# GpSimd's B and C products by pairs of units in a bidirectional Mamba block

## The chip, the cores and the metric

The kernel runs on one core of a Trainium2 chip. The metric is the time of one execution on the device in microseconds (us), the median of several runs. All tensors are float32.

## The reference

The input is a batch of 4 sequences of 1024 tokens with 128 features. A Mamba block runs over each sequence forward, and with other weights backward; both outputs and the input are summed and normalised, then comes a small feed-forward layer with quantised weights and a last layer norm. Cut to what matters here (for one direction):

```python
x, z = split(h @ W_in.T)                       # 256 channels each
x = silu(causal_conv(x))
dt, Bm, Cm = split(x @ Wx.T)                   # 64, 16 and 16 columns
dt = softplus(dt @ Wdt.T + bdt)
dA  = exp(dt[..., None] * A)                   # channels x 16 states
dBx = (dt * x)[..., None] * Bm[:, :, None, :]
def step(hc, inp):
    dA_t, dBx_t, C_t = inp
    hc = dA_t * hc + dBx_t                     # the scan over tokens
    return hc, einsum('bdn,bn->bd', hc, C_t)
y = (ys + x * D) * silu(z)
out = y @ W_out.T
x = layernorm(x + out_fwd + flip(out_rev))     # then the feed-forward layer, and a layer norm
```

The costly part is what stands for each channel, state and token: the factor dA, the term dBx (the **B product**), the scan, and the product of the scanned state with C (the **C product**), summed over states.

## The kernel before

**Groups.** A batch is worked in four groups s = 0 to 3: forward first half, forward second half, backward second half, backward first half, each over 512 tokens. There are 4 batches, so 16 groups. Groups s=1 and s=3 start their scans from states that s=0 and s=2 left (the carry).

**Units.** A group has 256 channels x 16 states = 4096 rows of 512 tokens. They are cut into 16 units of 2 x 128 rows; a unit is 128 partitions x 1024 columns. Units 0 to 7 are of the first 128 channels, units 8 to 15 of the others. `quad_of` says which four states (quad 0 to 3) a unit has: two neighbouring units always share a quad. `STATE_QUADS` gives the order of the quads, `slot_of` which of four spread rows r = 0 to 3 of dt and dt*x a unit reads (r = 0 and 1 for even and odd units of the first eight, 2 and 3 for the others).

**Engines.** Each engine runs an order written out by hand, with semaphores. Its loop has a step n = 0 to 15 for each unit of a group, and tables at the top of the file say at which step an engine does other work (`LATER_STAGES`, `CLOSING`, `TOKENS_TAKEN` and so on).
- ScalarE makes the factors (line 836, `EXPS_AFTER` says how far ahead), and makes the terms of the units of quad 3 by tokens: it multiplies transposed dt*x by columns of B (line 761), half of it at steps 0 to 4 of the group itself, after TensorE's `take_tokens` at step 0 (line 1414). Those are the token units 6, 7, 10 and 11. In s=0 and s=2 it also keeps the last state of each unit (line 776).
- GpSimd makes the B products of the other 12 units (line 582) into `ring`, a ring of 10 units, `B_AHEAD` = 4 units ahead of its own step, and the C products of the units in `POOL_C` (line 592) into `ch`, a ring of 4 units. At step 7 it makes the step product dt*x of the next group (line 604, called dtx below). In s=3, and in s=0 after the first, it makes the small numbers of a layer norm at step 6 (`both_norms`, lines 612 to 620).
- VectorE scans (line 1102, two halves of a unit), makes the C products that GpSimd doesn't, two neighbours in one instruction where it has both (line 1022) and else singly (line 1010), gates the output (line 1033) and prepares the norms.
- TensorE broadcasts C into PSUM for VectorE's C products (line 1353), adds two units of `ch` into the group's sum at each odd step, three units behind (`add_units`, line 1362), and does the projections and convolutions.
- SyncE issues the DMAs: spread rows (`load_step`, line 449: four copies of 256 KB for each r, rows 0 and 1 as soon as dtx is done, rows 2 and 3 when the units 14 and 15 of the group before are through), B and C rows (`load_bc`, line 462), and the stores.

**What waits for what around the change.** A B product waits for its spread row (at the first unit of a row), its B row, and for the slot in the ring, that is for the C product ten units earlier. A C product waits for the unit's scan and for a free place in `ch`. `add_units` waits for the C products of both units. A scan waits for its factor and its term. TensorE and ScalarE work in order, so what is behind a waiting instruction waits too: on TensorE the order around the end of a group is `add_units` of units 12 and 13 (step 15), then `take_tokens` (step 0 of the next group); on ScalarE the first token products (end of step 0) stand ahead of the factors of unit 1 (step 1), and normalising (step 8) ahead of the factors of unit 9.

Of the kernel before, what the change touches and what calls it, by code (L numbers as in the profile page):

```python
# [5 lines left out]
BATCH, SEQ, MODEL = 4, 1024, 128  # L6
# [21 lines left out]
LATER_STAGES = {"copy x_dbl": 0, "u0": 1, "u1": 2, "take u0": 2, "take u1": 3, "softplus": 5, "dtx": 7}  # L28
# [17 lines left out]
B_AHEAD = 4  # L46
# [15 lines left out]
NPC = sum(len(units) for units in POOL_C)  # L62
NVC = NG * UNITS - NPC
# [83 lines left out]

def vector_c(b, s, n=0):

    return NVC * b + sum(UNITS - len(POOL_C[i]) for i in range(s)) + sum(m not in POOL_C[s] for m in range(n))  # L150


def for_vector(s, n):

    return n not in POOL_C[s] or n ^ 1 not in POOL_C[s]


def c_banks(b, s, n=0):

    whole = sum(for_vector(i, m) for i in range(NG) for m in range(0, UNITS, 2))  # L160
    return (whole * b + sum(for_vector(i, m) for i in range(s) for m in range(0, UNITS, 2))
            + sum(for_vector(s, m) for m in range(0, n, 2)))


def joined(s, n):

    return n not in POOL_C[s] and n ^ 1 not in POOL_C[s]


def pool_c(b, s, n=0):  # L170

    return NPC * b + sum(len(POOL_C[i]) for i in range(s)) + sum(m in POOL_C[s] for m in range(n))


def build(nc, h, w_in, w_out, conv_w_f, conv_b_f, wx_f, wdt_f, bdt_f, alog_f, d_f,
# [10 lines left out]
    with ExitStack() as ctx:  # L186
# [154 lines left out]
        def wait_c_product(eng, b, s, n):  # L341

            if n in POOL_C[s]:
# [45 lines left out]
        def _(sp):  # L389
# [108 lines left out]
            def batch(b, first, last):  # L498
                for s in range(NG):
# [40 lines left out]
            load_bc(0, 0, 0)  # L540
# [3 lines left out]
            for k in range(1, B_QUADS):  # L544
                load_bc(0, 0, k)
# [16 lines left out]
        def _(pool):  # L562
# [10 lines left out]
            def times_b(b, s, n):  # L573
# [71 lines left out]
            for n in range(B_AHEAD):  # L645
                times_b(0, 0, n)
# [11 lines left out]
            batches(pool, batch)  # L658
            last_norms()
# [945 lines left out]
```

## Time and profile before

| | before |
|---|---|
| median of 3 runs (lowest, highest) | 877.95 us (875.75, 879.01) |
| span of the profiled execution, first to last instruction | 873.9 us |
| VectorE busy | 795.5 us (91%) |
| GpSimd busy | 794.5 us (91%) |
| ScalarE busy | 653.4 us (75%) |
| TensorE busy | 639.8 us (73%) |
| DMA, mean rate over the span | 124 GB/s |

The profile is of one execution of its own; its span is 4.05 us under the median of the runs, and what lies around the span isn't in it. Busy time is the time in which an engine works on an instruction; a wait for a semaphore isn't busy. In the timelines a line is a run of like instructions: start, time, engine, line of the kernel, operation, what it writes and reads, how many; in brackets at its end stands the idle time just before it, with what ended it.

### The profile page before, as it was taken

The numbers are of one execution on the slowest core, as the hardware profiler recorded it, in microseconds if no ns is written. First come the engines' busy times: TensorE is split into PE (matmuls) and PEld (weight loads), VectorE is DVE, ScalarE is ACT, GpSimd is POOL, SyncE is SP. The second block draws the span as 40 slices with busy tenths as digits, with TensorE's granted clock in tenths as the row PEclk, the third lists the DMA queues.
The fourth block names the chain that finished last, engine by engine and source line by source line (L and its number), as shares of the span: only waits on it lengthen the run. The fifth ranks groups of instructions, "written<-read, shape, count | busy, mean of one in ns | idle before, by whom it ended". The sixth has DMA issues, their size and how long they took to land. (4 is left out here: it accounts for less than half of the span.)

```text
span 873.9 us, 9782 instructions
## 1 busy us (share of the span) xinstructions
PE 639.8 (73%) x2650; PEld 260.7 (30%) x2650; DVE 795.5 (91%) x816; ACT 653.4 (75%) x1147; POOL 794.5 (91%) x391
## 2 busy tenths in 40 slices
PE   8578785967769596877769686877769686657584
PEld 4233231423324132323324132323324132123223
DVE  2368999999989999999999999999999999999966
ACT  3577786877987786977888786977888786965614
POOL 0397999999998999999999999999999999999925
PEclk9869798979899897989989897989989898877778
DMA  3895655574685566485585556485574656476003
GB/s 66 170 197 97 145 110 113 109 169 89 145 172 105 116 119 145 83 173 115 123 180 106 128 113 141 88 162 131 121 169 85 138 102 142 99 161 197 28 0 97
DMA packets 82103, 108.11 MB, mean 124 GB/s; under 512 B 43649, under 2 KB 56961, under 8 KB 81793
## 3 DMA queue, kind: packets, MB, share of 16 engines
q1 hardware_dynamic: 82048, 107.49, 57.7%
q8 instruction: 22, 0.36, 0.2%
q14 instruction: 33, 0.26, 0.1%
HBM read 33.80 MB, written 6.55 MB: 46 GB/s over the span
## 5 line engine op out<-in xcount | busy, mean ns | idle before, releaser
L582 POOL TENSOR_TENSOR ring<-step_rep,bc_rep 128x1024 f32<-128x1024 f32 x192 | 452.0, 2374 | 14.3 <-DMA step_rep<-step 11.4
L836 ACT ACTIVATE da_ps<-step_rep,neg_a 128x512 f32<-128x512 f32 x384 | 257.3, 691 | 89.3 <-DVE ring L1102 88.8
L592 POOL TENSOR_TENSOR ch<-ring,bc_rep 128x1024 f32<-128x1024 f32 x120 | 284.3, 2371 | 12.8 <-DVE ring L1102 12.0
L1362 PE MATMUL y_ps<-ch,stack 128*32 128x512 f32 x1024 | 162.7, 711 | 105.1 <-POOL ch L592 70.4
L1102 DVE TENSOR_TENSOR_SCAN ring<-da_ps,ring 128x512 f32<-128x512 f32 x192 | 220.3, 1201 | 20.8 <-ACT da_ps L836 10.7
L1102 DVE TENSOR_TENSOR_SCAN ring<-da_ps,carry,ring 128x512 f32<-128x512 f32 x192 | 232.2, 1261 | 3.3 <-ACT da_ps L836 3.3
L761 ACT ACTIVATE dbx_tok<-c_ps,b_cols 128x256 f32<-128x256 f32 x256 | 111.2, 491 | 34.4 <-PE c_ps L1414 30.1
L1022 DVE TENSOR_TENSOR ch<-ring,c_ps 128x2048 f32<-128x2048 f32 x56 | 126.5, 2259 | 0.0
L1353 PE MATMUL c_ps<-x_dbl,select 128*128 128x512 f32 x160 | 101.0, 718 | 31.3 <-DVE ch L1022 23.7
L1301 PE MATMUL pre<-h_t,w_conv 128*128 128x512 f32 x248 | 113.8, 601 | 3.8 <-ACT xs L713 2.7
L1426 PE MATMUL da_ps<-ident,dbx_tok 128*128 128x128 f32 x512 | 76.1, 283 | 26.4 <-DVE ring L1102 25.1
L836 ACT ACTIVATE ring<-step_rep,neg_a 128x512 f32<-128x512 f32 x128 | 83.9, 715 | 0.2
L1102 DVE TENSOR_TENSOR_SCAN ring<-ring,da_ps 128x512 f32<-128x512 f32 x64 | 73.0, 1198 | 11.7 <-ACT ring L836 6.5
L1362 PEld LDWEIGHTS y_ps<-ch,stack 128*32 128x32 f32 x1024 | 23.0, 116 | 199.8 <-POOL ch L592 114.4
L1102 DVE TENSOR_TENSOR_SCAN ring<-ring,carry,da_ps 128x512 f32<-128x512 f32 x64 | 77.0, 1257 | 4.6 <-ACT ring L836 2.9
L1426 PEld LDWEIGHTS da_ps<-ident,dbx_tok 128*128 128x128 f32 x512 | 58.0, 144 | 77.0 <-issue 76.6
L1301 PEld LDWEIGHTS pre<-h_t,w_conv 128*128 128x128 f32 x248 | 44.9, 189 | 70.1 <-issue 52.6
L1344 PE MATMUL pre<-x_dbl,wdt_t 128*128 128x512 f32 x62 | 42.8, 780 | 18.2 <-ACT u L733 14.9
L1353 PEld LDWEIGHTS c_ps<-x_dbl,select 128*128 128x128 f32 x160 | 29.6, 219 | 78.6 <-issue 37.6
L1379 PE MATMUL y_ps<-xs,diag_d 128*128 128x512 f32 x64 | 33.5, 638 | 6.7 <-DVE silu_z L1033 6.7
L604 POOL TENSOR_TENSOR step<-step,xs 128x1024 f32<-128x1024 f32 x15 | 35.5, 2367 | 0.3
L1414 PE MATMUL c_ps<-ident,step 128*128 128x128 f32 x128 | 26.1, 340 | 7.6 <-ACT dbx_tok L761 7.6
(188 smaller groups left out, 606.8 us busy)
## 6 DMA issues: line engine op xcount, KB each, us to landing
step_rep<-step SPq DMA_DIRECT2D x256, 256.0 KB, 5.4
bc_rep<-bc_rows SPq DMA_DIRECT2D x96, 256.0 KB, 5.0
h_res<-in_L_attn_hidden_states SPq DMA_DIRECT2D x4, 512.0 KB, 6.3
x_rows<-xn SPq DMA_DIRECT2D x7, 256.0 KB, 5.8
h_in<-in_L_attn_hidden_states SPq DMA_DIRECT2D x3, 512.0 KB, 6.9
xn_rows<-xhat SPq DMA_DIRECT2D x6, 256.0 KB, 2.0
bc_rep<-x_rows SPq DMA_DIRECT2D x1, 1536.0 KB, 9.3
step_rep<-xn_rows SPq DMA_DIRECT2D x1, 1536.0 KB, 6.6
```

Source lines behind the costliest of these rows:

```text
L582: nc.gpsimd.tensor_tensor(ring[:, i % RING], dtx_rep[:, r], b_rep[:, s % 2, k, :].unsqueeze(1).to_broadcast([P, 2, CHUNK]), ALU.mult).then ...
L592: nc.gpsimd.tensor_tensor(ch[:, n % CH_RING], ring[:, unit(b, s, n) % RING], c_rep[:, s % 2, k, :].unsqueeze(1).to_broadcast([P, 2, CHUNK] ...
L604: nc.gpsimd.tensor_tensor(dtx, dt, xs[:, s % 2], ALU.mult).then_inc(dtx_ready, 1)
L761: nc.scalar.activation(dbx_tok[k][:, 2 * f + t, :, i // NEAR, :, i % NEAR], c_ps[:, 1, t * INNER:(t + 1) * INNER].rearrange("p (a d) -> p ...
L836: nc.scalar.activation(bank, dt_rep[:, r, e, :], ACT.Exp, scale=neg_a[:, half_of(unit), 2 * (unit % 2) + e, g, k:k + 1]).then_inc(da_ready, 1)
L1022: nc.vector.tensor_tensor(ch[:, n % CH_RING:n % CH_RING + 2].rearrange("p u e t -> p (u e) t"), ring[:, i:i + 2].rearrange("p u e t -> p ( ...
L1102: nc.vector.tensor_tensor_scan(in_scan_order(slot, s), in_scan_order(factor, s), in_scan_order(term, s), initial, ALU.mult, ALU.add).then_ ...
L1301: ins = nc.tensor.matmul(bank, w_conv[:, g, k, a * P:(a + 1) * P], h_t[:, at:at + CHUNK], start=k == 0, stop=k == TAPS - 1)
L1344: nc.tensor.matmul(bank, wdt_t[:, GROUPS[s][0], a, :], x_dbl[:, s % 2, :], start=True, stop=True).then_inc(u_ps, 1)
L1353: nc.tensor.matmul(c_ps[:, 0, :], select[:, quad_of(s, n), :], x_dbl[:, s % 2, :], start=True, stop=True).then_inc(c_ps_ready, 1)
L1362: ins = nc.tensor.matmul(y_ps[column_block(m, e), half_of(m), :], stack[:], ch[:, m % CH_RING, e, :], start=False, stop=place_of(m) == STA ...
L1426: ins = nc.tensor.transpose(da_ps[:, half % DA_BANKS, t * P:(t + 1) * P], dbx_tok[quad_of(s, n)][:, t, at].rearrange("p h d l -> p (h d l) ...
```

## The change

GpSimd's B products are made for two neighbouring units in one instruction of 128 x 2048 columns (only units 0 and 1 of the very first group stay single), six units ahead instead of four, at even steps. Its C products are by pairs too: in every group pairs (0,1), (4,5), (8,9) and (12,13) are GpSimd's and the other four pairs VectorE's, so that a group has 8 and 8; before, GpSimd had 7 or 8 single units in a pattern for each group. In the last group GpSimd also makes unit 14's C product, alone. The product dtx moves from step 7 to step 6, where it now comes ahead of the norms of the same step. In the first half of the units the quads come in the order 0, 2, 1 instead of 0, 1, 2, and SyncE loads B and C rows in that order.

```diff
-LATER_STAGES = {"copy x_dbl": 0, "u0": 1, "u1": 2, "take u0": 2, "take u1": 3, "softplus": 5, "dtx": 7}
+LATER_STAGES = {"copy x_dbl": 0, "u0": 1, "u1": 2, "take u0": 2, "take u1": 3, "softplus": 5, "dtx": 6}
...
-B_AHEAD = 4
+PAIRS_AHEAD = 3
...
-STATE_QUADS = (((0, 1, 2, 3), (0, 3, 1, 2)),) * NG
+STATE_QUADS = (((0, 2, 1, 3), (0, 3, 1, 2)),) * NG
...
+BC_ORDER = (0, 2, 1)
...
-POOL_C = ((0, 1, 3, 8, 9, 12, 13),
-          (0, 2, 4, 5, 8, 9, 12, 13),
-          (0, 1, 4, 5, 9, 12, 13),
-          (0, 1, 4, 5, 8, 9, 12, 14))
...
+POOL_C = (0, 1, 4, 5, 8, 9, 12, 13)
+LAST_POOL_C = (0, 1, 4, 5, 8, 9, 12, 13, 14)
...
-                        for k in range(B_QUADS):
+                        for k in BC_ORDER:
                             load_bc(*nxt, k)
...
+            def times_b_pair(b, s, n):
 
                 group, r, k = NG * b + s, slot_of(n), quad_of(s, n)
                 if place_of(n) == 0:
                     pool.wait_ge(step_in[r], 2 * FAR * 16 * (group + 1))
+                    pool.wait_ge(step_in[r + 1], 2 * FAR * 16 * (group + 1))
                 if half_of(n) == 0:
                     pool.wait_ge(bc_in[s % 2][k], FAR * 16 * (group // 2 + 1))
                 i = unit(b, s, n)
                 wait_slot(pool, i)
...
+                wait_slot(pool, i + 1)
+                nc.gpsimd.tensor_tensor(ring[:, i % RING:i % RING + 2].rearrange("p u e t -> p (u e) t"),
+                                        dtx_rep[:, r:r + 2].rearrange("p u e t -> p (u e) t"),
+                                        b_rep[:, s % 2, k, :].unsqueeze(1).to_broadcast([P, 4, CHUNK]),
+                                        ALU.mult).then_inc(dbx_ready, 2)
...
+            def times_c_pair(b, s, n):
+
+                group, k = NG * b + s, quad_of(s, n)
+                pool.wait_ge(bc_in[s % 2][k], FAR * 16 * (group // 2 + 1))
+                pool.wait_ge(scanned, 2 * (UNITS * group + n + 2))
+                if not (group == 0 and n < CH_RING):
+                    pool.wait_ge(summed, UNITS * group + n - CH_RING + 2)
+                i = unit(b, s, n) % RING
+                nc.gpsimd.tensor_tensor(ch[:, n % CH_RING:n % CH_RING + 2].rearrange("p u e t -> p (u e) t"),
+                                        ring[:, i:i + 2].rearrange("p u e t -> p (u e) t"),
+                                        c_rep[:, s % 2, k, :].unsqueeze(1).to_broadcast([P, 4, CHUNK]),
+                                        ALU.mult).then_inc(ch_pool, 2)
...
-                    for n in range(UNITS):
-                        if n - 1 in POOL_C[s]:
-                            times_c(b, s, n - 1)
-                        if n + B_AHEAD < UNITS:
-                            if not by_token(s, n + B_AHEAD):
-                                times_b(b, s, n + B_AHEAD)
-                        elif not (last and s == NG - 1):
-                            times_b(*following(b, s), n + B_AHEAD - UNITS)
+                    for n in range(0, UNITS, 2):
+                        if n and by_pool(b, s, n - 2):
+                            times_c_pair(b, s, n - 2)
+                        ahead = n + 2 * PAIRS_AHEAD
+                        if ahead >= UNITS:
+                            if not (last and s == NG - 1):
+                                times_b_pair(*following(b, s), ahead - UNITS)
+                        elif not by_token(s, ahead):
+                            times_b_pair(b, s, ahead)
                         if n == LATER_STAGES["dtx"] and not (last and s == NG - 1):
                             times_step(*following(b, s))
                         if s == NG - 1 or (s == 0 and not first):
...
-            for n in range(B_AHEAD):
-                times_b(0, 0, n)
+            first_times_b(0)
+            first_times_b(1)
+            for n in range(2, 2 * PAIRS_AHEAD, 2):
+                times_b_pair(0, 0, n)
...
             batches(pool, batch)
+            times_c(BATCH - 1, NG - 1, UNITS - 2)
             last_norms()
...
-                            if joined(*prev[1:]):
-                                if prev[2] % 2:
-                                    times_c_pair(prev[0], prev[1], prev[2] - 1)
-                            elif prev[2] not in POOL_C[prev[1]]:
-                                times_c(*prev)
+                            if prev[2] % 2 and joined(*prev) and not by_pool(*prev):
+                                times_c_pair(prev[0], prev[1], prev[2] - 1)
```

`by_pool(b, s, n)` says whether a unit's C product is GpSimd's; the functions that count products for the semaphores (`pool_c`, `vector_c`, `c_banks`) follow it.

## Rows read from the trace of the kernel before

**Rows 1.** Stretch table: busy us (instructions) of each engine, clock, DMA share, GB/s.
```profile
550.00:600.00 50.00, 37.97 (x157) 14.71 (x156) 49.29 (x41) 41.56 (x77) 50.00 (x23) 0.93 0.64 133
```

**Rows 2.** VectorE's timeline: unit 5 in groups 1, 9, 10, 15; unit 1 (545.94).
```profile
111.12 2.45 DVE L1102 TENSOR_TENSOR_SCAN ring<-da_ps,carry,ring 128x512 f32<-128x512 f32 x2
...
509.38 2.45 DVE L1102 TENSOR_TENSOR_SCAN ring<-da_ps,carry,ring 128x512 f32<-128x512 f32 x2
...
545.94 9.10 DVE L1102 TENSOR_TENSOR_SCAN ring<-da_ps,ring 128x512 f32<-128x512 f32 x8 [0.85 <-ACT da_ps L836]
...
557.14 2.33 DVE L1102 TENSOR_TENSOR_SCAN ring<-da_ps,ring 128x512 f32<-128x512 f32 x2
...
802.83 2.45 DVE L1102 TENSOR_TENSOR_SCAN ring<-da_ps,carry,ring 128x512 f32<-128x512 f32 x2
```

**Rows 3.** GpSimd's timeline, group s=1 of batch 2: units 5, dtx, 13.
```profile
513.81 2.39 POOL L592 TENSOR_TENSOR ch<-ring,bc_rep 128x1024 f32<-128x1024 f32 x1
516.13 2.38 POOL L604 TENSOR_TENSOR step<-step,xs 128x1024 f32<-128x1024 f32 x1
...
539.31 2.38 POOL L592 TENSOR_TENSOR ch<-ring,bc_rep 128x1024 f32<-128x1024 f32 x1
```

**Rows 4.** TensorE's timeline at the start of group s=2 of batch 2.
```profile
541.83 1.93 PE L1362 MATMUL y_ps<-ch,stack 128*32 128x512 f32 x8 [4.36 <-POOL ch L592]
543.70 1.12 PE L1414 MATMUL c_ps<-ident,step 128*128 128x128 f32 x4
```

**Rows 5.** ScalarE's timeline at the same place.
```profile
544.85 0.49 ACT L761 ACTIVATE dbx_tok<-c_ps,b_cols 128x256 f32<-128x256 f32 x1 [2.93 <-PE c_ps L1414]
```

**Rows 6.** Waits: who for whom, us in total, times, longest.
```profile
ACT dbx_tok L761 <- PE c_ps L1414: 30.1, 12, 3.1
```

**Rows 7.** GpSimd's groups by shape: busy us, mean ns; idle before, releasers.
```profile
L582 POOL TENSOR_TENSOR ring<-step_rep,bc_rep 128x1024 f32<-128x1024 f32 x192 | 452.0, 2374 | 14.3 <-DMA step_rep<-step 11.4 <-DMA bc_rep<-bc_rows 2.9
L592 POOL TENSOR_TENSOR ch<-ring,bc_rep 128x1024 f32<-128x1024 f32 x120 | 284.3, 2371 | 12.8 <-DVE ring L1102 12.0 <-PE y_ps L1362 0.4 <-issue 0.3
...
L644 POOL TENSOR_TENSOR step<-step,xs 128x512 f32<-128x512 f32 x1 | 1.3, 1270 | 13.7 <-ACT step L893 13.7
```

**Rows 8.** VectorE's groups by shape.
```profile
L1102 DVE TENSOR_TENSOR_SCAN ring<-da_ps,carry,ring 128x512 f32<-128x512 f32 x192 | 232.2, 1261 | 3.3 <-ACT da_ps L836 3.3
L1102 DVE TENSOR_TENSOR_SCAN ring<-da_ps,ring 128x512 f32<-128x512 f32 x192 | 220.3, 1201 | 20.8 <-ACT da_ps L836 10.7 <-POOL ring L582 9.1 <-ACT ring L836 0.9
L1022 DVE TENSOR_TENSOR ch<-ring,c_ps 128x2048 f32<-128x2048 f32 x56 | 126.5, 2259 | 0.0
...
L1033 DVE TENSOR_TENSOR silu_z<-y_ps,silu_z 128x1024 f32<-128x1024 f32 x7 | 8.4, 1196 | 0.0
...
L1076 DVE TENSOR_REDUCE part_max<-xhat 128x1 f32<-128x512 f32 x6 | 3.9, 658 | 0.0
```

**Rows 9.** SyncE's issues of rows 0 and 1 after that dtx: first and last.
```profile
518.53 2.33 SPq L449 DMA_DIRECT2D step_rep<-step  x3
...
523.58 2.71 SPq L449 DMA_DIRECT2D step_rep<-step  x3
```

**Rows 10.** Stretch table by microseconds, as in rows 1: the copies end.
```profile
530.00:531.00 1.00, 0.93 (x3) 0.10 (x1) 1.00 (x2) 1.00 (x3) 1.00 (x2) 1.00 0.31 107
531.00:532.00 1.00, 0.00 (x0) 0.00 (x0) 1.00 (x2) 1.00 (x3) 1.00 (x1) 1.00 0.00 0
```

**Rows 11.** Accesses of the spread rows: time from issue to landing.
```profile
DMA to landing us min/median/max: 3.7/5.4/7.4
```

**Rows 12.** GpSimd's timeline, norms in group s=3 of batch 2.
```profile
611.92 0.24 POOL L612 TENSOR_SCALAR spread_of<-mv 128x4 f32<-128x4 f32 x1 [0.57 <-DVE mv L1066]
...
614.57 0.20 POOL L620 TENSOR_TENSOR bias<-rstd,neg_mean 128x8 f32<-128x8 f32 x1
```

**Rows 13.** ScalarE's timeline there: normalising, factors of unit 12.
```profile
614.80 1.65 ACT L788 ACTIVATE xhat<-resid,bias,rstd 128x128 f32<-128x128 f32 x4 [1.08 <-POOL bias L620]
...
626.08 1.30 ACT L836 ACTIVATE da_ps<-step_rep,neg_a 128x512 f32<-128x512 f32 x2
```

More of the change, by code:

```diff
@@ L56 @@
 FIRST_TOKENS_SCALED = (((3,), (0, 1)), ((3,), (2, 3)))
-POOL_C = ((0, 1, 3, 8, 9, 12, 13),
-          (0, 2, 4, 5, 8, 9, 12, 13),
-          (0, 1, 4, 5, 9, 12, 13),
-          (0, 1, 4, 5, 8, 9, 12, 14))
-NPC = sum(len(units) for units in POOL_C)
-NVC = NG * UNITS - NPC
+POOL_C = (0, 1, 4, 5, 8, 9, 12, 13)
+LAST_POOL_C = (0, 1, 4, 5, 8, 9, 12, 13, 14)
 LN1_EPS, LN2_EPS, QUANT_EPS, QB = 1e-5, 1e-3, 1e-5, 128.0
@@ L145, in last_of_slot, with by_pool, pool_c, for_vector @@
     return (r // 2) * (UNITS // DT) + 6 + r % 2
-def vector_c(b, s, n=0):
-    return NVC * b + sum(UNITS - len(POOL_C[i]) for i in range(s)) + sum(m not in POOL_C[s] for m in range(n))
-def for_vector(s, n):
-    return n not in POOL_C[s] or n ^ 1 not in POOL_C[s]
-def c_banks(b, s, n=0):
[L160 to L172, printed above, removed]
+def by_pool(b, s, n):
+    return n in (LAST_POOL_C if (b, s) == (BATCH - 1, NG - 1) else POOL_C)
+C_UNITS = tuple((b, s, n) for b in range(BATCH) for s in range(NG) for n in range(UNITS))
+def pool_c(b, s, n=0):
+    return sum(by_pool(*u) for u in C_UNITS if u < (b, s, n))
+def vector_c(b, s, n=0):
+    return sum(not by_pool(*u) for u in C_UNITS if u < (b, s, n))
+def for_vector(b, s, n):
+    return not by_pool(b, s, n) or not by_pool(b, s, n ^ 1)
+def joined(b, s, n):
+    return by_pool(b, s, n) == by_pool(b, s, n ^ 1)
+def c_banks(b, s, n=0):
+    return sum(for_vector(*u) for u in C_UNITS if u < (b, s, n) and u[2] % 2 == 0)
 def build(nc, h, w_in, w_out, conv_w_f, conv_b_f, wx_f, wdt_f, bdt_f, alog_f, d_f,
@@ L341, in wait_c_product @@
         def wait_c_product(eng, b, s, n):
-            if n in POOL_C[s]:
+            if by_pool(b, s, n):
                 eng.wait_ge(ch_pool, pool_c(b, s, n) + 1)
@@ L539, in _ @@
             store_rows(0, 0)
-            load_bc(0, 0, 0)
+            load_bc(0, 0, BC_ORDER[0])
             load_step(0, 0, 0)
@@ L543, in _ @@
             load_b_cols(0, 0)
-            for k in range(1, B_QUADS):
+            for k in BC_ORDER[1:]:
                 load_bc(0, 0, k)
@@ L571, in _, with first_times_b @@
             pool.wait_ge(half_ready, 1)
-            def times_b(b, s, n):
+            def first_times_b(n):
+                pool.wait_ge(step_in[n], 2 * FAR * 16)
+                pool.wait_ge(bc_in[0][0], FAR * 16)
+                nc.gpsimd.tensor_tensor(ring[:, n], dtx_rep[:, n],
+                                        b_rep[:, 0, 0, :].unsqueeze(1).to_broadcast([P, 2, CHUNK]),
+                                        ALU.mult).then_inc(dbx_ready, 1)
+            def times_b_pair(b, s, n):
                 group, r, k = NG * b + s, slot_of(n), quad_of(s, n)
@@ L589, in times_c @@
                 pool.wait_ge(scanned, 2 * (UNITS * group + n + 1))
-                if not (group == 0 and n < CH_RING):
-                    pool.wait_ge(summed, UNITS * group + n - CH_RING + 1)
+                pool.wait_ge(summed, UNITS * group + n - CH_RING + 1)
                 nc.gpsimd.tensor_tensor(ch[:, n % CH_RING], ring[:, unit(b, s, n) % RING],
@@ L1007, in times_c @@
                 dve.wait_ge(scanned, 2 * (UNITS * group + n + 1))
-                if not (group == 0 and n < CH_RING):
-                    dve.wait_ge(summed, UNITS * group + n - CH_RING + 1)
+                dve.wait_ge(summed, UNITS * group + n - CH_RING + 1)
                 nc.vector.tensor_tensor(ch[:, n % CH_RING], ring[:, unit(b, s, n) % RING],
@@ L1139, in _ @@
             batches(dve, batch)
[L1140 to L1143 removed]
+            times_c(BATCH - 1, NG - 1, UNITS - 1)
             gate_half(BATCH - 1, 1)
@@ L1451, in batch @@
                     for n in range(UNITS):
-                        if n % 2 and for_vector(s, n):
+                        if n % 2 and for_vector(b, s, n):
                             broadcast_c(b, s, n - 1)
@@ L1551, in _ @@
             last_output_half(1)
-            pe.wait_ge(ch_vector, NVC * BATCH)
+            pe.wait_ge(ch_vector, vector_c(BATCH, 0))
             pe.wait_ge(scanned, 2 * UNITS * NG * BATCH)
```

7 lines of the change are left out of this document (removed).

## The prediction, made before the change was built

> **What bounds the kernel now.** I read the stretch table first: in the middle of the run GpSimd is busy for all 50.00 us of a 50 us stretch and VectorE for 49.3 [rows 1]. Shares alone would let either be the limit, so I followed one turn of the group loop through the four engines' timelines. I mark time by the end of unit 5's two scans. From group s=1 to s=2 of batch 2 the mark moves from 511.83 (509.38 + 2.45) to 559.47 [rows 2]: 47.64 us. This is how it adds up. Unit 5's C product starts on GpSimd at 513.81, that is 1.98 after the mark, and the step product dtx ends at 518.51, 6.68 after it [rows 3]. Ten more products follow without a gap, the last of them unit 13's C product, which ends at 541.69, after 23.18 [rows 3]. TensorE waited 4.36 for exactly that product, added units 12 and 13, and only then transposed the tokens [rows 4]; ScalarE waited 2.93 for the transposition and made unit 1's factors of the next group behind it [rows 5]; VectorE waited 0.85 for those and began unit 1 at 545.94 [rows 2]. From the C product's end to unit 1 that is 4.25. Five scanned units and one C pair later the next mark comes: 13.5. The sum, 6.68 + 23.18 + 4.25 + 13.53, is the 47.64 measured. So this is a **loop through all engines**, and only the 1.98 in it is slack. The list of waits has ScalarE's wait for that transposition 12 times, 30.1 us in all [rows 6]. What a change puts between the mark and unit 13's C product lengthens every turn once it exceeds 1.98.
>
> **Price of a pair.** A product of 512 columns took 1.270 (one record), one of 1024 took 2.374 [rows 7]: 1.104 per 512 columns and 0.166 fixed. Estimate for 2048: 0.166 + 4 x 1.104 = 4.58. Neighbours start 2.32 apart (513.81 to 516.13 [rows 3]), 0.05 less than they last, so pairs start 4.53 apart where two singles take 4.64. Ends: 4.64 if nothing fixed is saved, 4.47 if all 0.166 is. I take 4.53, which treats the pair as the singles are treated. The Trainium skill (GPSIMD Engine Reference, section 3.1) gives 4497 ns for a float product of 2048 columns, while the line through the rows gives 4580; by its figure the whole sum below would come to about 976 in place of 981.
>
> **GpSimd's work** hardly changes. Per group it had 12 B, on average 7.5 C products and dtx: 20.5 x 2.32 = 47.6. Now it has ten pairs and dtx: 45.3 + 2.36 = 47.7. The eighth C product eats what pairing saves. **VectorE** gives up 0.5 units a group and its singles: of 56 pairs [rows 8] and 24 singles (136 units by the lists in the code), 63 pairs and one single are left. A pair takes 2.26 and the next instruction starts some 0.08 before its end, so some 10 us leave VectorE over the run, in a loop that does not wait for its work alone.
>
> **The order on GpSimd** is what counts. Written out, a group is now: C01, B89, C45, B12-13, dtx of the next group, (norms), B14-15, C89, next B01, next B23, C12-13, next B45. Three steps change the loop.
> 1. C45 waits for both units, so it starts at the mark and takes a whole pair; B12-13 now stands ahead of dtx, which moved from step 7 to step 6. Mark to end of dtx: 0.1 + 2 x 4.53 + 2.36 = 11.5. Before it was 6.68.
> 2. Dtx starts the eight copies of the spread rows 0 and 1. SyncE issued them from 518.53 on, the last three from 523.58 to 526.29 [rows 9]; the DMA engines were still busy in the microsecond from 530 and idle in the next [rows 10]. So both rows are there 11.9 after dtx ended (518.51). The time from issue to landing was 3.7 to 7.4, median 5.4 [rows 11]; the last issue starts at about 525.7, which bounds it between 10.9 and 14.6, the latter far from the traffic seen; I keep 10.9 to 12.6 (the median). Before, next B0 needed only row 0 and came after six products (13.9). Now next B01 needs both rows after only two pairs (9.06). GpSimd stands for about 2.9, and C12-13 is queued behind it: dtx to start of next B01 is 12.0 with the wake-up. SyncE's later loads stand behind the same eight issues but are wanted later.
> 3. Next B01, next B23, C12-13: 2 x 4.53 + 4.58 = 13.64.
> Then 4.25 to unit 1 and 13.43 to the next mark (5 x 2.25 + 2.18). **Sum for s=1 to s=2: 11.5 + 12.0 + 13.64 + 4.25 + 13.43 = 54.85**, against 47.64. No cover is left: VectorE's own work in such a group (16 x 2.25 + 4 x 2.18 = 44.7) is shorter, so it waits for unit 1's factors. From s=2 to s=3 the scans take a carry, 2.36 a unit instead of 2.25 (1.261 against 1.201 a half [rows 8], each half starting 0.08 before the last one ends), and a gate lies in it (1.20 long, 1.12 to the next start [rows 8]): 56.5.
>
> **Groups with a layer norm** (s=3, and s=0 after the first). The norms stand behind dtx now; before, they stood ahead of it and behind unit 6 alone. They ran from 611.92 to 614.77, 2.85 [rows 12]; ScalarE waited 1.08 for them, and made unit 12's factors at 626.08 + 0.7, 12.05 after it started to normalise at 614.80 [rows 13]. Now normalising starts 11.5 + 2.85 + 0.1 = 14.45 after the mark, and unit 12 at 26.5. From there: units 12 to 15, a C pair, the 0.6 of the maximum [rows 8], units 0 to 5, two C pairs, a gate where there is one: 31.2 from s=3 to s=0, 30.3 from s=0 to s=1. Turns: **57.7 and 56.8**. The wait for the rows is hidden there: norms, B14-15 and C89 take over 12.
>
> **Sum.** From the mark of group 1 (111.12 + 2.45 = 113.57) to that of the last group (802.83 + 2.45 = 805.28) [rows 2] there are 14 turns, 691.7 us. Now: 4 x 54.85 + 4 x 56.5 + 3 x 57.7 + 3 x 56.8 = 788.9, so 97.2 more. The ends are smaller: in group 0 the first pair comes 2.2 later than a single (4.53 - 2.32) and the longer way to dtx is partly hidden by its slow start, which I bound by 0 and the 7.2 of a full turn and put at 2.9; in the last group there is no dtx, but C14 is on GpSimd behind C12-13 and the final sum waits for it, at most a pair's end and a single more, put at 2.6. Span 873.9 + 102.7 = 976.6. The median of the runs, 877.95, is 4.05 above the span; with that, **981 us**. Bounds of this case: five pair starts a turn at 4.47 or 4.64 are 3 less or 6 more over the run; landing at 10.9 or 12.6 is 9 less or 5 more; some 10 each way for the two ends of the run. 955 to 1003.
>
> **Rivals.** (a) The loop is open at one place: the token chain is not what holds unit 1, as VectorE waited there only 0.85. Then GpSimd's row with the DMA wait, 10 x 4.53 + 2.36 + 2.9 = 50.6, sets the eight turns without norms, and the norms the other six: 748 against 691.7, 940 us with the ends. For it: little slack is visible only at one wait; against: the measured turn closes to a hundredth. (b) ScalarE's late norms are absorbed too: six turns at 51.0, 711, about 900. (c) **Faster**: only GpSimd's rate counts, as its 50.00 in 50 suggests. The mechanism is the fixed part of its products: turns of 47.7, and 50.5 with norms, are 685, 7 less: 871, or 863 with the whole 0.166 saved. It decides only if both rows land within 9.06 of dtx's end, and in the rows they take 11.9. (d) A pair costs two singles, so that nothing is saved: 987, inside the forecast's range.
>
> **Chances.** Forecast with (d) 0.62; (a) 0.10; (b) 0.10; within 0.5% (what a measurement of this kernel can tell from no change) 0.05; (c) 0.13. Slower in all 0.82. The range 890 to 1003 takes in the forecast, (a) and (b), 0.82.
>
> **What would show it.** The pair's row: mean near 4580 ns. On GpSimd's timeline a wait of about 2.9 for the copies ahead of next B01 in s=1 and s=2, and waits for scans ahead of C01 and C45. On VectorE waits near 9 for ScalarE at unit 1 in s=2 and s=3, and 6 or 7 at units 9 to 12 in s=3 and s=0. VectorE and GpSimd both near 80% busy. I am wrong if the copies land within two pairs, if a pair is far below 4.4, or if unit 1 starts with no wait for the tokens.

## The result, and the profile after

| | before | after |
|---|---|---|
| median of 4 runs each (lowest, highest) | 878.48 us (875.75, 879.09) | 1003.81 us (1000.02, 1004.18) |
| ratio, 95% interval | | 1.143 (1.140 to 1.147) |
| span of the profiled execution | 873.9 us | 1002.3 us |
| GpSimd busy | 794.5 us | 793.2 us |
| VectorE busy | 795.5 us | 787.1 us |
| TensorE busy | 639.8 us | 663.8 us |

The change costs 125 us. The forecast was 981 us with a range of 890 to 1003; the time lies 0.8 above the end of the range. The direction and the mechanism held; one term was too small in eight turns, and another in six.

Short names, as in the prediction: C45 is the C product of units 4 and 5, next B01 the B product of units 0 and 1 of the next group.

First the page of the kernel after: the busy line, two lines of the costliest groups and, from the list of waits (who for whom, us in total, times, longest us), those between engines that grew most, with the wait ahead of a B product that stands for the copies.

```profile
PE 663.8 (66%) x2618; PEld 273.8 (27%) x2618; DVE 787.1 (79%) x800; ACT 654.2 (65%) x1147; POOL 793.2 (79%) x241
...
L595 POOL TENSOR_TENSOR ring<-step_rep,bc_rep 128x2048 f32<-128x2048 f32 x95 | 430.3, 4537 | 41.7 <-issue 30.6
L618 POOL TENSOR_TENSOR ch<-ring,bc_rep 128x2048 f32<-128x2048 f32 x64 | 289.6, 4525 | 106.7 <-DVE ring L1132 95.5
```

```profile
PE y_ps L1386 <- POOL ch L618: 160.9, 27, 13.5
DVE ring L1132 <- ACT da_ps L867: 109.3, 24, 8.6
...
ACT dbx_tok L792 <- PE c_ps L1438: 103.6, 15, 12.6
POOL ch L618 <- DVE ring L1132: 95.5, 41, 8.5
...
ACT xhat L819 <- POOL bias L647: 44.4, 7, 8.6
...
POOL ring L595 <- issue: 30.6, 7, 4.6
```

GpSimd does the same work (793.2 against 794.5 us) in a span 128 us longer. Of the engines only TensorE works noticeably longer, by 24 us; everybody waits in a ring: VectorE for ScalarE, ScalarE for TensorE, TensorE for GpSimd, GpSimd for VectorE. ScalarE's wait for the transposed tokens was 30.1 in [rows 6] and is 103.6. A pair takes 4537 ns (B) and 4525 ns (C), where the line through [rows 7] gave 4580; it saves some 0.2 us on two singles. The Trainium skill (GPSIMD Engine Reference, section 3.1) gives 4497 ns for an elementwise add of 2048 float columns, a figure that the prediction used for a product; the two groups of products here lie 40 and 28 above it.

Now the same turn as in [rows 2 to 5], from s=1 to s=2 of batch 2. GpSimd's timeline (start, time, engine, line, operation, count; idle time ahead of it in brackets):

```profile
584.00 4.54 POOL L618 TENSOR_TENSOR ch<-ring,bc_rep 128x2048 f32<-128x2048 f32 x1 [2.74 <-DVE ring L1132]
588.49 4.56 POOL L595 TENSOR_TENSOR ring<-step_rep,bc_rep 128x2048 f32<-128x2048 f32 x1
592.98 2.38 POOL L631 TENSOR_TENSOR step<-step,xs 128x1024 f32<-128x1024 f32 x1
595.32 4.55 POOL L595 TENSOR_TENSOR ring<-step_rep,bc_rep 128x2048 f32<-128x2048 f32 x1
599.81 4.53 POOL L618 TENSOR_TENSOR ch<-ring,bc_rep 128x2048 f32<-128x2048 f32 x1
608.44 9.00 POOL L595 TENSOR_TENSOR ring<-step_rep,bc_rep 128x2048 f32<-128x2048 f32 x2 [4.10 <-issue]
617.40 4.49 POOL L618 TENSOR_TENSOR ch<-ring,bc_rep 128x2048 f32<-128x2048 f32 x1
```

VectorE's, TensorE's and ScalarE's timelines of the same turn, the first with both marks:

```profile
581.32 2.45 DVE L1132 TENSOR_TENSOR_SCAN ring<-da_ps,carry,ring 128x512 f32<-128x512 f32 x2
...
626.15 9.08 DVE L1132 TENSOR_TENSOR_SCAN ring<-da_ps,ring 128x512 f32<-128x512 f32 x8 [8.56 <-ACT da_ps L867]
...
637.32 2.33 DVE L1132 TENSOR_TENSOR_SCAN ring<-da_ps,ring 128x512 f32<-128x512 f32 x2
```

```profile
622.04 1.94 PE L1386 MATMUL y_ps<-ch,stack 128*32 128x512 f32 x8 [10.87 <-POOL ch L618]
623.91 1.12 PE L1438 MATMUL c_ps<-ident,step 128*128 128x128 f32 x4
```

```profile
625.06 0.49 ACT L792 ACTIVATE dbx_tok<-c_ps,b_cols 128x256 f32<-128x256 f32 x1 [11.20 <-PE c_ps L1438]
```

The marks are 583.77 and 639.65: the turn takes 55.88 where it took 47.64. Its parts beside the forecast:

| part of the turn s=1 to s=2 | forecast | measured |
|---|---|---|
| mark to end of dtx (595.36) | 11.5 | 11.59 |
| end of dtx to start of next B01 (608.44) | 12.0 | **13.08** |
| B01, B23, C12-13 (end 621.89) | 13.64 | 13.45 |
| C12-13 to unit 1 (626.15) | 4.25 | 4.26 |
| unit 1 to the next mark | 13.43 | 13.50 |

The wait of 4.10 ahead of 608.44 stands under "issue". What it is for is shown by experiment 1, and by the landing of the last copy 0.2 us before its end, further down.

### The profile page after: what moved, and what is told of

Same layout as the page of the kernel before. It is cut to its first block, busy times and chain, and to the rows that moved or that the text cites. A ratio compares the mean times of both kernels' runs of the same rounds, so it can differ in the third digit from the quotient of the medians.

```text
span 1002.3 us, 9596 instructions
## 1 busy us (share of the span) xinstructions
PE 663.8 (66%) x2618; PEld 273.8 (27%) x2618; DVE 787.1 (79%) x800; ACT 654.2 (65%) x1147; POOL 793.2 (79%) x241
## 3 DMA queue, kind: packets, MB, share of 16 engines
HBM read 33.80 MB, written 6.55 MB: 40 GB/s over the span
## 4 chain that ended last, share of the span: by engine, by line
DVE 23%; PE 23%; issue 20%; POOL 19%; ACT 8%; SPq 4%; DMA 2%; POOLq 0%; DVEq 0%; ACTq 0%
DVE ring L1132 17%; POOL ring L595 9%; PE pre L1325 7%; POOL ch L618 6%; PE y_ps L1386 5%; DVE ch L1052 4%; SPq L452 4%; ACT da_ps L867 3%; PE da_ps L1450 2%; POOL step L631 2%; PE y_ps L1403 1%; PE c_ps L1438 1%; DMA step_rep<-step 1%; ACT dbx_tok L792 1%; PE c_ps L1377 1%
## 5 line engine op out<-in xcount | busy, mean ns | idle before, releaser
L595 POOL TENSOR_TENSOR ring<-step_rep,bc_rep 128x2048 f32<-128x2048 f32 x95 | 430.3, 4537 | 41.7 <-issue 30.6
L618 POOL TENSOR_TENSOR ch<-ring,bc_rep 128x2048 f32<-128x2048 f32 x64 | 289.6, 4525 | 106.7 <-DVE ring L1132 95.5
L1386 PE MATMUL y_ps<-ch,stack 128*32 128x512 f32 x1024 | 170.8, 745 | 172.0 <-POOL ch L618 160.9
L792 ACT ACTIVATE dbx_tok<-c_ps,b_cols 128x256 f32<-128x256 f32 x256 | 110.9, 488 | 108.3 <-PE c_ps L1438 103.6
L1325 PE MATMUL pre<-h_t,w_conv 128*128 128x512 f32 x248 | 130.3, 674 | 38.1 <-ACT xs L744 37.2
L1052 DVE TENSOR_TENSOR ch<-ring,c_ps 128x2048 f32<-128x2048 f32 x63 | 142.4, 2260 | 0.0
L1450 PE MATMUL da_ps<-ident,dbx_tok 128*128 128x128 f32 x512 | 83.4, 304 | 51.8 <-DVE ring L1132 51.4
L1450 PEld LDWEIGHTS da_ps<-ident,dbx_tok 128*128 128x128 f32 x512 | 64.0, 156 | 105.1 <-issue 105.1
L1325 PEld LDWEIGHTS pre<-h_t,w_conv 128*128 128x128 f32 x248 | 51.1, 215 | 114.9 <-issue 64.0
L1377 PE MATMUL c_ps<-x_dbl,select 128*128 128x512 f32 x128 | 75.0, 670 | 0.0
L819 ACT ACTIVATE xhat<-resid,bias,rstd 128x128 f32<-128x128 f32 x28 | 11.5, 482 | 44.4 <-POOL bias L647 44.4
```

The source lines that it names most:

```text
L595: nc.gpsimd.tensor_tensor(ring[:, i % RING:i % RING + 2].rearrange("p u e t -> p (u e) t"), dtx_rep[:, r:r + 2].rearrange("p u e t -> p (u ...
L618: nc.gpsimd.tensor_tensor(ch[:, n % CH_RING:n % CH_RING + 2].rearrange("p u e t -> p (u e) t"), ring[:, i:i + 2].rearrange("p u e t -> p ( ...
L792: nc.scalar.activation(dbx_tok[k][:, 2 * f + t, :, i // NEAR, :, i % NEAR], c_ps[:, 1, t * INNER:(t + 1) * INNER].rearrange("p (a d) -> p ...
L1052: nc.vector.tensor_tensor(ch[:, n % CH_RING:n % CH_RING + 2].rearrange("p u e t -> p (u e) t"), ring[:, i:i + 2].rearrange("p u e t -> p ( ...
L1325: ins = nc.tensor.matmul(bank, w_conv[:, g, k, a * P:(a + 1) * P], h_t[:, at:at + CHUNK], start=k == 0, stop=k == TAPS - 1)
L1377: nc.tensor.matmul(c_ps[:, 0, :], select[:, quad_of(s, n), :], x_dbl[:, s % 2, :], start=True, stop=True).then_inc(c_ps_ready, 1)
```

## The experiments

**Theory**: the order on GpSimd makes the loss, through the loop. C45, B12-13 and dtx stand between the mark and the start of the copies; then GpSimd stands still for the copies with C12-13 queued behind that wait; C12-13 holds TensorE, and so the tokens, ScalarE and unit 1. **Rivals**: the wide instruction itself; the loop is open at unit 1; the eighth C product. Experiments 1 to 6 are the changed kernel with one edit, 7 is the kernel before with one edit, 8 to 10 are the changed kernel with several. Beside experiments 1, 3, 4 and 6 the kernel before took 880.94 us, beside 2, 5, 7 and 8 876.86, beside 9 and 10 876.98. The times of 1 to 7 are of a single execution and have no interval, so differences of a few microseconds are not read from them. In the cuts of the edits "..." stands for lines left out.

A turn of the loop can be read in each trace as the time from the start of C45 on GpSimd to that of the next group (C4 where it is two singles; in the kernel before, from mark to mark). Means in us over the 14 turns from group 1 on; the last column is their sum:

| kernel | us | s1→s2 | s2→s3 | s3→s0 | s0→s1 | 14 turns |
|---|---|---|---|---|---|---|
| before | 878.48 | 47.87 | 48.17 | 49.31 | 53.22 | 691.7 |
| forecast | 981 | 54.85 | 56.5 | 57.7 | 56.8 | 788.9 |
| after | 1003.81 | 56.11 | 57.99 | 59.21 | 58.09 | 808.3 |
| pairs as two singles | 970.38 | 54.72 | 56.43 | 56.72 | 55.78 | 782.1 |
| no copies | 961.69 | 51.94 | 53.50 | 59.32 | 57.72 | 772.9 |
| tokens early | 974.75 | 54.23 | 54.02 | 59.01 | 57.57 | 782.8 |
| norms first | 1008.50 | 55.94 | 58.05 | 60.33 | 60.85 | 819.5 |
| dtx first | 944.95 | 51.95 | 53.81 | 55.81 | 55.92 | 758.2 |
| C12-13 early | 966.23 | 51.63 | 53.07 | 59.80 | 57.65 | 771.2 |
| reordered | 872.51 | 47.57 | 47.81 | 50.94 | 52.23 | 691.0 |
| reordered, once more | 873.52 | 47.28 | 47.64 | 51.02 | 51.87 | 688.4 |
| reordered, singles | 879.45 | 48.72 | 48.76 | 51.77 | 51.72 | 700.4 |
| reordered, tokens late | 877.51 | 47.61 | 48.34 | 50.95 | 52.04 | 692.8 |

**1. Is it the copies? Leave them out.** Groups after the first read the first group's spread rows.

```diff
                 group = NG * b + s
+                if group:
+                    return
...
-                    pool.wait_ge(step_in[r], 2 * FAR * 16 * (group + 1))
...
+                    pool.wait_ge(step_in[r], 2 * FAR * 16)
...
```

> The changed kernel without the copies that spread dt and dtx, after the first group (left out: all later groups read the first group's spread rows). Loop theory: next B01 comes 9.0 after dtx in place of 13.3, so the eight turns without norms lose 4.3 each, the norm turns nearly nothing: 34 less, about 969. Rival 'the copies are the whole loss' (GpSimd waits for nothing else that counts): about 880 to 890. Rival 'GpSimd's wait is covered': no change, 1004.

Measured: 961.69 us. GpSimd's timeline at the same place has no wait ahead of next B01, and VectorE's wait at unit 1 fell from 8.56 to 3.72:

```profile
577.09 4.53 POOL L620 TENSOR_TENSOR ch<-ring,bc_rep 128x2048 f32<-128x2048 f32 x1
581.56 9.04 POOL L597 TENSOR_TENSOR ring<-step_rep,bc_rep 128x2048 f32<-128x2048 f32 x2
```

```profile
599.32 9.08 DVE L1134 TENSOR_TENSOR_SCAN ring<-da_ps,ring 128x512 f32<-128x512 f32 x8 [3.72 <-ACT da_ps L869]
```

The eight turns without norms are 34.6 us shorter together (456.4 to 421.8), 4.3 each, the wait that went; the six with norms stay (351.9 and 351.1), so the landing is hidden there, as forecast.

**2. The same wait, covered instead of removed**: dtx and the norms behind C45, ahead of B12-13.

```diff
                         ahead = n + 2 * PAIRS_AHEAD
+                        if n == LATER_STAGES["dtx"] and not (last and s == NG - 1):
+                            times_step(*following(b, s))
+                        if n == CLOSING["deviation"] and (s == NG - 1 or (s == 0 and not first)):
+                            both_norms(2 * b if s else 2 * b - 1)
                         if ahead >= UNITS:
...
```

> The changed kernel with dtx (and the norms behind it) right after C45, ahead of B12-13. Loop theory: mark to end of dtx 7.05 in place of 11.6; three pairs, 13.5, then cover the landing of both rows (13.1 to 13.6); turns without norms fall by 4.0; normalising starts at 10.0 in place of 14.5, but the other loop holds the norm turns at about 55.5, 2.5 less: 47 less in all, about 957. Rival 'only the copies' wait counts': as without the copies, 962. Rival 'width of the pairs': no change.

Measured: 944.95 us, 59 below the changed kernel. The copies now have three pairs as cover, and GpSimd's group of B products has 4.0 idle in place of 41.7:

```profile
L595 POOL TENSOR_TENSOR ring<-step_rep,bc_rep 128x2048 f32<-128x2048 f32 x95 | 430.4, 4547 | 4.0 <-DMA bc_rep<-bc_rows 2.7
```

The turn s=1 to s=2 is 51.95, the same as without any copies (51.94): covering the wait is worth as much as having none. The norms come a pair earlier, too: turns with norms lose 2.2 to 3.4.

**3. The norms alone ahead of B12-13 and dtx.**

```diff
+                        if n == CLOSING["deviation"] and (s == NG - 1 or (s == 0 and not first)):
+                            both_norms(2 * b if s else 2 * b - 1)
                         if ahead >= UNITS:
...
```

> The changed kernel with the norms of step 6 right behind C45, ahead of B12-13 and dtx. Loop theory: normalising starts 7.6 after the mark in place of 14.5, but dtx, the rows and C12-13 come 2.85 later, so in those turns the other loop takes over (59.9 and 59.3 in place of 58.4 and 57.6): about 10 more, 1013. Rival 'late norms are the loss in those groups': 7 less in each of 7, about 955.

Measured: 1008.50 us. ScalarE gets its norms earlier and nothing is won, since dtx comes later by them: the wait for the copies, in the list of waits 7 times and 30.6 us in the changed kernel, now comes in every group, and the turns with norms grow by 1.1 and 2.8.

```profile
POOL ring L595 <- issue: 62.9, 15, 5.1
```

So a turn with norms holds two ways of nearly the same length, by the norms and by the copies; moving one ahead of the other pays only if the other has room.

**4. The tie from TensorE to unit 1**: transpose the next group's tokens ahead of the sum of units 12 and 13.

```diff
+                        if n == UNITS - 1 and not (last and s == NG - 1):
+                            take_tokens(*following(b, s), 1)
                         if n % 2 and n >= 3:
                             add_units(b, s, n - 3)
...
-                        if n == TOKENS_TAKEN[1] and NG * b + s:
-                            take_tokens(b, s, 1)
```

> The changed kernel with TensorE's second transposition of tokens ahead of its addition of units 12 and 13 instead of behind it. Loop theory: unit 1 no longer waits for GpSimd's pair C12-13; the next tie, the projection u0 behind the same addition, holds unit 3 instead, so turns without norms fall by about 4.3 to 51.6, the norm turns by under 1: about 970. Rival 'GpSimd's own row is the limit' or 'the copies are': no change, within 3 of 1004.

Measured: 974.75 us, 29 less. Rival (a) of the prediction (that unit 1 isn't held by the tokens) falls. But only part of the wait goes; VectorE's timeline shows unit 1 without a wait and the next one at unit 3, and ScalarE's shows what holds that one:

```profile
602.86 4.56 DVE L1132 TENSOR_TENSOR_SCAN ring<-da_ps,ring 128x512 f32<-128x512 f32 x4
612.41 2.34 DVE L1132 TENSOR_TENSOR_SCAN ring<-da_ps,ring 128x512 f32<-128x512 f32 x2 [4.99 <-ACT da_ps L867]
```

```profile
610.74 0.69 ACT L764 ACTIVATE u<-pre,bdt 128x512 f32<-128x512 f32 x1 [5.93 <-PE pre L1368]
```

The projection of dt stands behind the same sum on TensorE: with one tie cut, the next instruction in the queue is the tie, and it holds unit 3.

**5. Cut the loop at C12-13 instead**: in s=1 and s=2 it goes ahead of next B01.

```diff
-                        if n and by_pool(b, s, n - 2):
+                        if n and by_pool(b, s, n - 2) and not (n == 14 and s in C_EARLY):
                             times_c_pair(b, s, n - 2)
+                        if n == 10 and s in C_EARLY:
+                            times_c_pair(b, s, 12)
```

> The changed kernel with the pair C12-13 moved into the wait for the rows, ahead of next B01, in s=1 and s=2 alone. GpSimd waits as long for the rows, but does the pair in that time. Loop theory: the addition of units 12 and 13 comes 8 earlier, next B01 some 4 later, turns without norms fall by 5: 40 less, about 964. Rival 'GpSimd's sum of work and wait is the limit': the wait of about 4 in eight turns is filled, 33 less at most only if nothing waits behind it; rival 'B is what VectorE waits for': slower than 1004, since next B01 comes later.

Measured: 966.23 us; the eight turns without norms are 37.6 shorter, 4.7 each. VectorE waits here for next B01 itself ("DVE ring <- POOL ring", 21.5 us) and no longer for the tokens at unit 1. GpSimd's timeline from s=1 to s=2 of batch 2 shows that it does not wait for the copies either: C12-13 waits for its scans, and next B01 (594.70) follows it without a gap.

```profile
590.21 4.53 POOL L619 TENSOR_TENSOR ch<-ring,bc_rep 128x2048 f32<-128x2048 f32 x1 [3.81 <-DVE ring L1135]
594.70 13.51 POOL L596 TENSOR_TENSOR ring<-step_rep,bc_rep 128x2048 f32<-128x2048 f32 x3
```

Leaving the copies out was worth 34.6 in these turns, this order 37.6. Both open the same loop, so the two do not add, and the runs do not split the loss between the copies and what was queued behind them.

**6. Is it the wide instruction?** Every pair as two instructions of 1024 columns in its place.

```diff
-                nc.gpsimd.tensor_tensor(ring[:, i % RING:i % RING + 2].rearrange("p u e t -> p (u e) t"),
+                for d in range(2):
+                    i = unit(b, s, n) + d
+                    wait_slot(pool, i)
+                    nc.gpsimd.tensor_tensor(ring[:, i % RING], dtx_rep[:, r + d],
...
+                for m in (n, n + 1):
+                    pool.wait_ge(scanned, 2 * (UNITS * group + m + 1))
...
```

> The changed kernel with every pair issued as two instructions of 1024 columns, in the same order and with the same waits for both rows; only a unit's own scan, slot and place are waited for. Loop theory (order and landing set the turn, not the width): the way from the mark to the end of dtx is shorter by one product, 9.5 in place of 11.6, the rest is 0.45 longer; norm turns gain about 2. Some 25 us less than the changed kernel, about 978. Rival 'the pairs as such, their coarse waits': back to about 880. Rival 'pairing saves much on GpSimd': slower than 1004, by 0.1 for each of 159 pairs, about 1020.

Measured: 970.38 us. Two singles cost GpSimd 22 us more of work and the kernel is 33 faster. GpSimd's timeline in s=0 of batch 2 shows why: C4 no longer waits for unit 5.

```profile
505.75 2.38 POOL L617 TENSOR_TENSOR ch<-ring,bc_rep 128x1024 f32<-128x1024 f32 x1 [0.89 <-DVE ring L1130]
510.12 2.36 POOL L617 TENSOR_TENSOR ch<-ring,bc_rep 128x1024 f32<-128x1024 f32 x1 [1.99 <-DVE ring L1130]
512.43 4.66 POOL L595 TENSOR_TENSOR ring<-step_rep,bc_rep 128x1024 f32<-128x1024 f32 x2
517.03 2.38 POOL L629 TENSOR_TENSOR step<-step,xs 128x1024 f32<-128x1024 f32 x1
```

From the product that starts after unit 5's scan to the end of dtx are 9.29 us (510.12 to 519.41) against 11.36 with pairs (584.00 to 595.36). Width as such is not what costs; but a pair starts when its second unit is ready, and in this order that stands at the head of the loop. It is about a quarter of the 125 us, as far as one execution tells.

**7. Is it the eighth C product?** The kernel before, with single products, and the changed kernel's units for GpSimd.

```diff
-POOL_C = ((0, 1, 3, 8, 9, 12, 13),
-          (0, 2, 4, 5, 8, 9, 12, 13),
-          (0, 1, 4, 5, 9, 12, 13),
-          (0, 1, 4, 5, 8, 9, 12, 14))
+POOL_C = ((0, 1, 4, 5, 8, 9, 12, 13),) * NG
```

> The kernel before with only the new split: GpSimd has the C products of units 0, 1, 4, 5, 8, 9, 12, 13 in every group, as single instructions, everything else as before. Loop theory: the loop itself has the same length, but GpSimd's row grows by 0.5 products a group on average, 2.3 us in every second group, and it was full: about 10 more, 890. Rival 'the split is what costs': near 1000. Rival 'VectorE is the limit': up to 8 less, 873.

Measured: 887.41 us, some 10 above its neighbour of 876.86. GpSimd is busy for 812.9 us of 885.5, with hardly a gap in the turn. So, as far as one execution tells, the changed sharing costs some 10 us by itself when the products are single; it is not what makes 125.

**8. The order put right, with the pairs kept**: C45, norms, dtx, B12-13, B14-15, C89, next B01, C12-13, next B23, next B45, and the tokens early as in 4.

```diff
-                        if n and by_pool(b, s, n - 2):
+                        if n == 12:
+                            times_c_pair(b, s, n)
+                        elif n < 14 and n and by_pool(b, s, n - 2):
                             times_c_pair(b, s, n - 2)
...
```

The rest of the edit moves dtx and the norms ahead of B12-13, and the tokens as in 4.

> The changed kernel with the same pairs in another order: C45, norms, dtx, B12-13, B14-15, C89, next B01, C12-13, next B23, next B45, and TensorE's second transposition of tokens ahead of its addition of units 12 and 13. Loop theory: the rows' landing is covered by three pairs, normalising starts 7.6 after the mark, C12-13 comes 4.5 earlier; no loop is longer than GpSimd's own row, 47.5 without and 50.6 with norms: 684 for 14 turns against 692 before, 865 to 880 us in all. Rival 'pairs as such cost': stays above 930.

Measured: 872.51 us (10 runs), ratio to before 0.996 (0.993 to 0.999). Both groups of pairs run with next to no wait:

```profile
L595 POOL TENSOR_TENSOR ring<-step_rep,bc_rep 128x2048 f32<-128x2048 f32 x95 | 430.5, 4546 | 4.3 <-DMA bc_rep<-bc_rows 2.7
...
L618 POOL TENSOR_TENSOR ch<-ring,bc_rep 128x2048 f32<-128x2048 f32 x64 | 289.8, 4528 | 16.4 <-DVE ring L1132 16.3
```

The same pairs, of the same length, in another order: 131 us. With the tokens left where the changed kernel has them it is still 126 (experiment 10, 877.51). The new sharing, the new order of the quads and the six units ahead are the same in all of them, so this settles that the order on GpSimd is the loss.

**9. What is a pair worth in that order?** The reordered kernel with singles as in 6, beside the same reordered kernel with pairs once more.

> The reordered kernel with every pair made as two instructions of 1024 columns, in the same places. Theory: in this order GpSimd's own work sets the turn (91% busy, hardly a wait), so a pair now shows what it saves, 2 x 2.32 - 4.49 = 0.15 us each, ten pairs a turn, 1.5 a turn, 22 over 15 turns: about 894. Rival: the order does not wait for GpSimd's rate, and the earlier end of the first of two singles gives back as much as the pair saves, as it gave 33 in the order of the changed kernel: 865 to 875.

> The reordered kernel with pairs once more, on the same chip as its twin with singles: 872, and 22 below that twin if a pair's saving counts in this order; the same as it within 0.5% if the saving is given back.

Measured: 879.45 us with singles (12 runs; to before 1.0024, 1.0006 to 1.0043) and 873.52 with pairs (12 runs; 0.9942, 0.9916 to 0.9967). The pair is worth 5.9 us: neither 22 nor nothing. The groups of B and C products of the kernel with singles have hardly any idle time; GpSimd is the limit there:

```profile
L595 POOL TENSOR_TENSOR ring<-step_rep,bc_rep 128x1024 f32<-128x1024 f32 x190 | 445.2, 2383 | 2.5 <-DMA bc_rep<-bc_rows 2.5
...
L617 POOL TENSOR_TENSOR ch<-ring,bc_rep 128x1024 f32<-128x1024 f32 x128 | 300.3, 2377 | 1.6 <-PE y_ps L1384 1.5
```

Its turns without norms are 48.7, which is GpSimd's own row: 20 products, each starting 2.32 after the one before, and dtx at 2.31. With pairs that row is 10 x 4.49 + 2.31 = 47.2, and the turns are 47.3 to 47.8. With norms GpSimd's row would be some 50.1 with pairs (47.2 and the 2.85 of [rows 12]), but these turns take 50.9 to 52.2 beside 51.7 with singles: there GpSimd is no longer the limit, and what it saves is not passed on.

**10. Does the reordered kernel need the tokens early?** The same without edit 4.

> The reordered kernel with the transposition of the tokens back behind the sum of units 12 and 13, as in the changed kernel. Theory: with C12-13 right behind next B01 (it ends some 7 us before the mark plus a turn needs it) the tie from TensorE to unit 1 is covered for the most part: 872 to 885. Rival: the tie still delays unit 1 of each group, as it did in the changed kernel, where taking it off gave 29: 895 to 905.

Measured: 877.51 us (10 runs; 1.0002, 0.9978 to 1.0026), 4 above its twin where the same edit gave 29 in the changed kernel. (The 29 is of single executions.) With C12-13 ahead of B23 the tie is covered for the most part; two cuts of one loop don't add.

## Why the prediction missed its range, and what of it held

**The loop and its path: held.** Four of the five parts of the turn came within 0.2, VectorE waited 8.56 at unit 1 where "near 9" was forecast, and GpSimd and VectorE are at 79% each. Experiments 1, 4 and 5 show the ties one by one. (The terms of the forecast turn as printed add up to 54.82, not 54.85; that is 0.1 us over four turns.)

**The step that failed: the copies' landing, "dtx to start of next B01 is 12.0".** It measured 13.08 from s=1 to s=2, and 13.56 (651.26 to 664.82) from s=2 to s=3. I had put the landing at the end of the traffic in [rows 10]. The traffic itself was forecast well. The stretch table of the kernel after, in steps of 0.2 us (columns as in [rows 1]), has it end 12.0 after dtx:

```profile
607.20:607.40 0.20, 0.20 (x1) 0.03 (x1) 0.20 (x1) 0.20 (x1) 0.00 (x0) 0.50 0.20 62
607.40:607.60 0.20, 0.20 (x1) 0.00 (x0) 0.20 (x1) 0.20 (x2) 0.00 (x0) 0.50 0.01 0
607.60:607.80 0.20, 0.20 (x2) 0.04 (x1) 0.20 (x1) 0.20 (x2) 0.00 (x0) 0.50 0.00 0
```

GpSimd began at 608.44, 1.0 after the last byte moved. The end of traffic is not the landing. SyncE's timeline of the kernel after has the last two of the eight issues, and the rows of the spread-row accesses have the issue and the landing of the eighth alone, first in the kernel after, then in the kernel before (where it was issued at 525.70):

```profile
601.90 1.69 SPq L452 DMA_DIRECT2D step_rep<-step  x2
```

```profile
L452 SPq DMA_DIRECT2D step_rep<-step x1: 1034/1034/1034, 602.6 to 602.6; - x1
...
DMA to landing us min/median/max: 5.7/5.7/5.7
```

```profile
L449 SPq DMA_DIRECT2D step_rep<-step x1: 601/601/601, 525.7 to 525.7; - x1
...
DMA to landing us min/median/max: 5.7/5.7/5.7
```

In the kernel after the eighth copy lands at 608.23 (602.55 + 5.68), 0.8 after the traffic and 0.2 before GpSimd begins. In the kernel before it landed at 531.39 (525.70 + 5.69). Both are 12.9 after the end of dtx: the copies took as long as before, and the landing was in the old trace, but I read the end of the traffic (11.9) for it. The median of 5.4 for a copy, which gave my upper bound (12.6), was too short for this one. From s=2 to s=3 the eighth took 6.2 to land. The Trainium skill (DMA: Bandwidth & Descriptors, Anatomy of one DMA) says, for copies issued by GpSimd, that the semaphore waits until the last byte is confirmed in the target memory; the 0.8 us here between traffic and landing, with copies issued by SyncE, agrees with that. Price: the turns without norms took 56.11 and 57.99 instead of 54.85 and 56.5, **11 us** in all.

**A second one: unit 12 at 26.5, and with it "57.7 and 56.8" for the turns with norms.** They took 59.21 and 58.09, **8 us** in all. Normalising started 14.53 after the mark (forecast 14.45), and ScalarE's factors of unit 12 were ready at 26.5, as forecast; but unit 12 was scanned 27.28 after the mark in s=3 of batch 2, because unit 10, two units ahead of it, waited. Its terms come from TensorE, whose eight convolution matmuls stand ahead of them. TensorE's timeline, the stretch table over them, and VectorE's timeline:

```profile
705.41 1.07 PE L1386 MATMUL y_ps<-ch,stack 128*32 128x512 f32 x8
714.54 5.23 PE L1325 MATMUL pre<-h_t,w_conv 128*128 128x512 f32 x8 [8.07 <-ACT xs L744]
719.62 1.03 PE L1450 MATMUL da_ps<-ident,dbx_tok 128*128 128x128 f32 x8
```

```profile
716.00:717.00 1.00, 1.00 (x2) 0.33 (x1) 1.00 (x2) 1.00 (x3) 0.71 (x1) 0.50 0.98 332
717.00:718.00 1.00, 1.00 (x3) 0.43 (x2) 0.56 (x1) 1.00 (x2) 0.21 (x1) 0.67 0.88 164
```

```profile
720.31 4.79 DVE L1132 TENSOR_TENSOR_SCAN ring<-ring,carry,da_ps 128x512 f32<-128x512 f32 x4 [2.75 <-issue]
```

Same place in the kernel before, TensorE's timeline:

```profile
617.08 3.70 PE L1301 MATMUL pre<-h_t,w_conv 128*128 128x512 f32 x8 [0.62 <-ACT xs L713]
```

After a wait of 8.07 TensorE was granted 0.50 of its clock (1.2 GHz) and the eight took 5.23 in place of 3.70; in s=0 of batch 3, after a wait of 5.24, 6.73. In all six of the turns with norms the same eight took 5.23 to 6.73 (in s=0 of batch 2 after a wait of only 1.93), in the eight turns without norms 3.70. Where they took longer, unit 12 came later by about as much: 5.23, 6.07 and 6.58 in the three groups s=3 go with 27.28, 28.19 and 28.64. A longer wait on a loop made the next piece of that loop slower, and I had priced every instruction as in the kernel before. This is read from the timelines; no run takes the slow matmuls away.

**The ends.** Group 1's mark moved by 7.6 us (forecast 2.9). Of that, 3.3 is not of the change: VectorE's half of the first dtx stands at 25.07 instead of 21.80 in this execution, since TensorE's first eight matmuls took 6.55 instead of 3.67 in it; in experiments 1, 3 and 6, which keep the changed order, they took 3.67. That is more than the 0.8 by which the time lies beyond the range, so on which side of that end it fell is chance; the two terms above were too small either way. The end of the span, behind the last group's mark, grew by 4.2 (forecast 2.6). Sum of the misses in the span: 19.4 in the turns, 4.7 at the start, 1.6 at the end, together the 25.7 between 976.6 and 1002.3.

**The rivals.** (a), the loop open at unit 1, falls by experiment 4 and by VectorE's 8.56. (b), late norms absorbed, needed turns of 51.0 with norms; they took 59.21 and 58.09, ScalarE waits 44.4 for the norms, and without the copies these turns stay as long (experiment 1). (d), a pair at the price of two singles, falls by 4537 ns. (c), faster by GpSimd's saved starts, needed the rows within 9.06 us of dtx; they took 12.9 and more. Where the order gives them that time (experiment 8), the gain comes, at 0.4 to 0.6%.

## What to carry to other kernels

Where engines work in order, follow one turn through all of them before pricing an instruction: what stands between a mark and the step that releases the next turn is paid in full, at every turn, whatever it saves in busy time. Two units in one instruction start when the second is ready and end when both are done, so give a fused instruction a place where neither end is on the loop. For the time at which a copy can be used, add that copy's own time to landing to its issue; the end of the traffic comes too early.

## What the runs showed of the hardware that was not expected

- Between the last traffic of the eight copies and the landing of the last of them lay 0.8 us, and 0.2 more until the product that waited for it began.
- After waits of 2 to 8 us inside the loop TensorE's granted clock was 0.50 for a part of the eight matmuls of 128x512 behind them, and they took 5.23 to 6.73 us instead of 3.70; its busy time grew by 24 us with 32 matmuls fewer.
- In the profiled execution of the kernel after, the first eight matmuls of 128x512 took 6.55 us instead of 3.67: mostly 1.06 each until 14.5 us into the span, the length that they have where a clock of 0.50 is on record, and 0.59 behind it. The records of the granted clock begin there, with 1.00; in the kernel before they begin at 8.0, ahead of the first of these matmuls (8.32). The 1.00 that the stretch table prints before that point has no record behind it. Six of the 13 traces start in the slow way, among them reordered ones.
- Pairs run back to back start 4.49 us apart though each lasts 4.53 to 4.56, about the 0.05 less that singles show too.
